# Causal mask of the first attention's maxima: from matmuls of TensorE to an add-and-maximum operation of VectorE

### What is the reference?

```python
xn = _ln(x, g_attn, b_attn)
qkv = (xn @ qkv_w + qkv_b).reshape(b, s, 3, H, HD)
...
scores = jnp.einsum('bhqd,bhkd->bhqk', q, k) / np.sqrt(HD).astype(np.float32)
causal = jnp.triu(jnp.ones((s, s), dtype=bool), 1)
scores = jnp.where(causal[None, None], -jnp.inf, scores)
attn_w = jax.nn.softmax(scores, axis=-1)
attn = jnp.einsum('bhqk,bhkd->bhqd', attn_w, v)
```

### What was edited?

The mask matmuls on the first scores and their table `mask_qk_h` go. GpSimd builds a row block `LATER` (zeros, with the mask in the last 128 columns) at the start of the first attention. For an item with the diagonal, VectorE adds the last `width` columns of `LATER` to the scores, takes the maximum in the same operation, and writes the sums, which nobody reads, to one of two bf16 buffers. Each such operation also waits until the one before the last has ended, since the buffers alternate. Items without the diagonal, and the second attention, keep the reduction.

```diff
-        halves = (("ident_h", "ident_b"), ("mask_qk_h", "mask_qk"), ("mask_kq_h", "mask_kq"))
+        halves = (("ident_h", "ident_b"), ("mask_kq_h", "mask_kq"))
...
+        LATER = work[:, 20, 0:CH]
+        SUMS = [work[:, 20, CH + i * CH // 2:CH + (i + 1) * CH // 2].bitcast(BF16) for i in range(2)]
...
                     mm = nc.tensor.matmul(dst2[par][:, 0:width], q_cols(p, 2 * pr + par, qt * P, P)[rows, :],
-                                          KP[p][rows, pr, half * CH:half * CH + width], start=True, stop=not diag)
-                if diag:
-                    for part in range(2):
-                        for par in range(2):
-                            rows = slice(RT * par, RT * par + RT)
-                            at = width - P + 64 * part
-                            mm = nc.tensor.matmul(dst2[par][:, at:width], w["ident_h"][rows, part, :], w["mask_qk_h"][rows, part, 64 * part:P],
-                                                  start=False, stop=part == 1)
+                                          KP[p][rows, pr, half * CH:half * CH + width], start=True, stop=True)
                 mm.then_inc(sems["scores1"], 1)
...
-                    nc.vector.tensor_reduce(dst, SA[bank_at(gi, i, par) % 3][:, 0:width], AX.X,
-                                            ALU.max).then_inc(sems["scores1_read"], 1)
+                    src = SA[bank_at(gi, i, par) % 3][:, 0:width]
+                    if diag:
+                        if gi * NU + 2 * i + par - 1 > 0:
+                            dve.wait_ge(sems["scores1_read"], gi * NU + 2 * i + par - 1)
+                        nc.vector.tensor_tensor_reduce(out=SUMS[par][:, 0:width], in0=src, in1=LATER[:, CH - width:CH], scale=1.0,
+                                                       scalar=-3.0e38, op0=ALU.add, op1=ALU.max,
+                                                       accum_out=dst).then_inc(sems["scores1_read"], 1)
+                    else:
+                        nc.vector.tensor_reduce(dst, src, AX.X, ALU.max).then_inc(sems["scores1_read"], 1)
...
                 def _(dve):
                     nc.vector.memset(KP[0], 1.0).then_inc(s_init[0], 1)
+                    if causal:
+                        dve.wait_ge(s_later, 2)
...
                 def _(pool):
+                    if causal:
+                        pool.memset(LATER, 0.0).then_inc(s_later, 1)
+                        pool.wait_ge(s_later, 1)
+                        diagonal = LATER[:, CH - P:CH].rearrange("p (a n) -> p a n", a=1)
+                        nc.gpsimd.affine_select(out=diagonal, in_=diagonal, pattern=[[0, 1], [-1, P]], compare_op=ALU.is_ge, fill=NEG,
+                                                base=0, channel_multiplier=1).then_inc(s_later, 1)
```

More of the change, by code:

```diff
@@ L113, in build @@
                 ("head_sel", [P, H], F32), ("head_back", [H, P], F32), ("sim_sum", [H, P], F32), ("iota", [P, CH // P, E], F32),
-                ("ident_h", [P, 2, P], BF16), ("mask_qk_h", [P, 2, P], BF16), ("mask_kq_h", [P, 2, P], BF16),
+                ("ident_h", [P, 2, P], BF16), ("mask_kq_h", [P, 2, P], BF16),
                 ("exp_sel", [E, E, P], BF16), ("bc_sel", [6 * DS, 2 * DS, P], BF16)):
@@ L597, in dve_max @@
                 dve.wait_ge(sems["scores1"], gi * NP1 + i + 1)
-                pr, qt, half, width, _ = s1[i]
+                pr, qt, half, width, diag = s1[i]
                 unit, at = part_of(i)
@@ L651, in run_attention @@
             ahead = [min(2, GROUPS - 1 - g) for g in range(GROUPS)]
-            v_init, s_w2 = sem(f"{tag}_v_init"), sem(f"{tag}_w")
+            v_init, s_w2, s_later = sem(f"{tag}_v_init"), sem(f"{tag}_w"), sem(f"{tag}_later")
             s_init = [sem(f"{tag}_init{p}") for p in range(NB)]
```

### What did one profiled run look like?

The page is one execution under the profiler, slowest core; times in us unless marked ns, Lnnn a source line. Parts: engine busy times, 40 slices in busy tenths (PEclk is TensorE's granted clock), DMA queues, the critical chain, the costliest instruction groups (busy, mean ns, idle before and its releaser), DMA issues. The chain is left out here.

```text
span 2688.1 us, 37988 instructions
## 1 busy us (share of the span) xinstructions
PE 2128.1 (79%) x13727; PEld 803.0 (30%) x13727; DVE 1868.3 (70%) x3014; ACT 1491.8 (55%) x2121; POOL 653.8 (24%) x889
## 2 busy tenths in 40 slices
PE   4489999987989565588778876773899999999974
PEld 2233333332434365123223322221122222222212
DVE  3478888853554343277777777782899999999943
ACT  4336666664555343245445544542377777777774
POOL 0100000000000245365666566662000000000000
PEclk9679999998999777699889989985699999999996
DMA  4531111103000022012122212221011101010003
GB/s 125 152 117 52 44 63 44 50 32 105 1 0 0 17 60 56 25 56 66 56 71 71 67 53 70 75 70 48 26 32 34 39 27 39 27 39 27 27 20 94
DMA packets 126770, 139.63 MB, mean 52 GB/s; under 512 B 31160, under 2 KB 88344, under 8 KB 126240
## 3 DMA queue, kind: packets, MB, share of 16 engines
q1 hardware_dynamic: 124544, 133.10, 16.6%
q0 software_dynamic: 2048, 4.20, 0.5%
HBM read 82.81 MB, written 52.82 MB: 50 GB/s over the span
## 5 line engine op out<-in xcount | busy, mean ns | idle before, releaser
L607 DVE TENSOR_REDUCE m_cat<-ps 128x1 f32<-128x512 f32 (+3 forms) x1824 | 1041.2, 628 | 123.1 <-PE ps L486 72.5
L580 ACT ACTIVATE work<-ps 128x1024 f32<-128x1024 f32 (+3 forms) x896 | 785.3, 932 | 385.8 <-PE ps L516 223.2
L486 PE MATMUL ps<-work 50*128 50x512 bf16 (+3 forms) x1792 | 509.6, 375 | 139.4 <-DMA work<-scratch_q 58.7
L547 PE MATMUL ps<-work 128*32 128x512 f32 (+3 forms) x3584 | 440.5, 564 | 0.7 <-ACT work L580 0.5
L1884 POOL TENSOR_TENSOR work<-work 128x512 f32<-128x512 f32 x256 | 325.1, 1275 | 133.9 <-DVE work L1787 112.1
L486 PEld LDWEIGHTS ps<-work 50*128 50x128 bf16 x1792 | 133.7, 93 | 675.1 <-DVE m_cat L607 522.0
L1547 PE MATMUL ps<-work,w_ident 128*128 128x512 f32 x512 | 294.4, 693 | 49.7 <-POOL work L1884 48.9
L516 PE MATMUL ps<-work 53*128 53x512 bf16 (+3 forms) x1792 | 282.5, 358 | 21.6 <-ACT work L580 13.8
L1673 ACT ACTIVATE ps<-work,a_neg 128x512 f32<-128x512 f32 x256 | 175.9, 688 | 205.3 <-DVE work L1787 202.6
L1775 DVE TENSOR_TENSOR work<-work,ps 128x1024 f32<-128x1024 f32 x128 | 154.2, 1205 | 150.5 <-PE ps L1540 121.1
L628 POOL CAST m_parts<-m_neg 40x128 bf16<-40x128 f32 x48 | 13.7, 285 | 883.2 <-DVE m_neg L619 883.2
(11 more groups left out here) (293 smaller groups left out, 2550.1 us busy)
## 6 DMA issues: line engine op xcount, KB each, us to landing
work<-scratch_c SPq DMA_DIRECT2D x128, 256.0 KB, 3.2
scratch_o<-work SPq DMA_DIRECT2D x64, 256.0 KB, 2.3
work<-scratch_k SPq DMA_DIRECT2D x128, 100.0 KB
work<-scratch_q SPq DMA_DIRECT2D x128, 100.0 KB
scratch_q<-work SPq DMA_DIRECT2D x48, 128.0 KB, 2.4
scratch_k<-work SPq DMA_DIRECT2D x48, 128.0 KB, 2.4
scratch_q<-w_W SPq DMA_DIRECT2D x48, 128.0 KB, 2.8
scratch_k<-w_W SPq DMA_DIRECT2D x48, 128.0 KB, 2.6
```

Of the source, the lines that this page charges most:

```text
L486: mm = nc.tensor.matmul(dst2[par][:, 0:width], q_cols(p, 2 * pr + par, qt * P, P)[rows, :], KP[p][rows, pr, half * CH:half * CH + width], ...
L547: mm = nc.tensor.matmul(OB[32 * j:32 * j + 32, off:CH], VP[p][:, kc, j, :], src, start=(kc == 0), stop=(kc == lastk[qh]))
L580: nc.scalar.activation(EB[slot_at[n]][pr][:, :, off:CH], SB[pr][:, :, off:CH], ACT.Exp, scale=SCALE).then_inc(sems["exp_done"], 1)
L607: nc.vector.tensor_reduce(dst, SA[bank_at(gi, i, par) % 3][:, 0:width], AX.X, ALU.max).then_inc(sems["scores1_read"], 1)
```

### How fast was the old version?

| what | value |
|---|---|
| median of three runs | 2689.47 us |
| profiled execution, its own time | 2689.9 us |
| its span | 2688.1 us |
| mean granted TensorE clock | 0.895 of full |
| busy: TensorE, VectorE, ScalarE, GpSimd | 79%, 70%, 55%, 24% |
| first attention's maxima reductions | from 122.6 us on |
| last mask matmul on first scores | at 580.2 us |
| those mask matmuls (L493) | 1024, 96.1 us busy |

### Did it help?

The kernel needs nearly the same time, 0.3% less.

The changed kernel takes 2682.36 us (median of 13 runs, 2671.89 to 2686.47) against 2689.47 us (13 runs of the kernel before, 2683.75 to 2695.64). The ratio is 0.997 with a 95% interval of 0.9958 to 0.9981: some 7 us faster, where 20 us slower was forecast.

The account below looks back on a forecast made before the run. VectorE and TensorE were taken to pace each other, with VectorE the limit after the change. The matmuls' removal gained 46 us, but hand-overs of 130 ns made it 22 us more over 16 groups: 2710 us, range 2662 to 2752.

Parts of the forecast that it names:

- 46 us gained: First attention, 16 groups: with mask matmuls gone and VectorE 96% busy, a group takes 25.4 us instead of 28.3.
- some 68 us lost: First attention's 32 reductions a group become add-and-maximum operations, each adding 130 ns on VectorE for handing over the maximum.
- Streaming costs the same: VectorE, first attention: adding 512 elements out of PSUM takes 692 ns, a reduction 686.
- The hand-over costs 130 ns: VectorE's hand-over of the maximum beside the written sums, estimated as two thirds of its smallest operation, 193 ns.
- TensorE gains some 4 us a group: First attention: removing 64 mask matmuls a group, up to 0.22 us each and overlapping, means TensorE stops being the limit.
- VectorE would then be the limit, 96% busy: First attention after the change: VectorE reaches the second attention's 96% share, with 28.6 us work in a 29.7 us group.
- GpSimd's mask hides behind the first loads: Start of the first attention: GpSimd's preparation of the mask is hidden behind the first loads.
- The rival named in the prediction: Hand-over hidden in the operation's end, under 40 ns, VectorE 96% busy: about 2660 us; chance of any faster outcome 0.27.

### Why was the prediction wrong?

The forecast was 2710 us (2662 to 2752), as the balance of two terms: 46 us gained by removing the mask matmuls from TensorE, and some 68 us lost by handing over the maximum from each add-and-maximum operation on VectorE. **The main cause of the measured outcome is that both terms are small. Taken alone, the removal of the matmuls gained 10 us (2679.85 us against 2689.97), and the new operation alone cost 5 us (2695.14 us, with the matmuls kept beside it).** Their sum, 5 us faster, is close to the 7 us measured for the whole change. The two errors pulled in opposite directions: with the hand-over at its measured 10 ns and the 46 us kept, the same sum would have said some 41 us faster, 2649 us, and missed by 33 us on the other side, where the forecast missed by 28.

- **Streaming costs the same: right.** The main instruction takes 686 ns for 512 columns, as the reduction does.
- **The hand-over costs 130 ns, two thirds of the smallest operation: wrong, and the step that turned the sign.** There is a second instruction for it, 83 ns long, but where another operation follows at once it starts together with it, within the overlap that two neighbouring operations have in any case (611 ns from start to start at 512 columns, 607 behind a reduction, where one operation stands as 686 ns). Its price with all else of the operation is 5.2 us / 512 = 10 ns. The duration of a small operation was taken for a cost in series. The Trainium skill, "VectorE: DVE Perf Modes", section "Two Vector instructions with no wait between them", says that an operation which also writes out its accumulator is two instructions, and: "A held instruction starts only when every earlier Vector instruction has finished". The trace agrees on the two instructions (512 reads of 83 ns); and these reads were not held, as they start some 75 ns (median) before the main operation ahead of them is over.
- **TensorE gains some 4 us a group: wrong.** A group at full clock got 0.7 us shorter by the whole change (27.3 from 28.0 us, means) and 0.6 us by the removal alone (27.4 us). The estimate was drawn from matmuls that stand at 0.19 to 0.22 us each, but four of them delay the next weight load by only 0.08 us. They use 64 rows each, two on either half of the array, and they overlap with the scores: read one by one in one such place of the trace, two of the four start 0.00 and 0.07 us after the second scores matmul, which stands as 0.28 us, and the other two 0.12 and 0.18 us after it. The Trainium skill, "TensorE: Matmul & The Clock Gate", section "Part 3: Packing small matmuls — row/col tiling", says that several small matmuls in different tiles of the array run at the same time; the trace agrees, with 0.36 us of recorded busy time that costs 0.08 us.
- **VectorE would then be the limit, 96% busy: wrong.** In a group at full clock it is busy 24.4 of 27.4 us, 89%. Each step is a chain over both engines: values, first scores, a read by VectorE that frees a bank of the ring, the next scores, values again. With VectorE reading only half of the columns, its work fell from 24.4 to 15.7 us a group, but the group only from about 27.4 to 25.7 us, with TensorE still busy 23.3 us of it. That the ring hid most of the mask matmuls' time was thought of as well and fell: with half of the columns read, the kernels with and without mask matmuls took 2655.78 and 2653.48 us, and their groups at full clock 26.2 and 25.5 us.
- **Not foreseen: TensorE then waits for the maxima themselves.** Once a group it needs the maxima in three parts, which come by way of VectorE, GpSimd and a DMA. From 170 to 570 us it waited for that DMA 4.5 us before, 8.4 us after the change and 9.9 us with the matmuls' removal alone. A group at full clock was longer by about that wait: in the changed kernel 27.0 us with next to none, and 27.3 to 27.5 us with 0.4 to 0.5. So these waits, 4 to 5 us more in all, probably kept back part of the gain; no run took them away alone.
- **Not foreseen: part of the gain is lost to TensorE's clock.** In the profile after, six groups had 3.4 to 6.8 us at 1.2 GHz, in the profile before one. These six groups took 174.5 us, 10 us more than six of 27.4 us; the one before took 2.5 us more than its neighbours. Over many runs the loss is smaller: the granted clock over the span is 0.891 as a mean of 13 runs after and 0.894 of 16 runs before, and among those 16 a clock lower by 0.001 went with 1.1 us more, so by this estimate it is some 3 us. No run changed the clock alone.
- **GpSimd's mask hides behind the first loads: right.** The first operation on scores starts at 121.3 us after, 122.6 before, and what it waited for last was TensorE in both.

The rival named in the prediction, a hidden hand-over with a time of about 2660 us, had the hand-over right and the gain too large: it let VectorE be busy 96% of a group, as if the matmuls had been what held it up, where it stayed at 89%.

### What carries over to other kernels?

A recorded duration is not a price: take the distance from start to start of neighbouring instructions, or from the instruction ahead of a group to the one behind it with and without the group, before summing. That holds for short matmuls on half of the rows as for a second instruction that reads out an accumulator. Where two engines alternate over few buffers, busy shares of 94% and 86% do not say that relieving the busier one moves the time; a run with the work of one of them halved does. And a step made shorter can meet a wait that was hidden before: here the time that the maxima need on their way back into the queries.

### What did the runs show of the hardware?

- An accumulator read of 83 ns on VectorE overlaps with the operation ahead of it and with the next (it starts some 75 ns before the one ends); an add-and-maximum of PSUM and SBUF data costs about 10 ns more than a maximum alone (5.2 us over 512).
- Four mask matmuls of 64 rows, two on either half of TensorE's array, recorded at 0.19 to 0.22 us each and 0.36 us together, delayed the next weight load by 0.08 us.
- TensorE's granted clock fell to half for 3.4 to 6.8 us at a time in a stretch in which it was busy about 91%. Between the second turning of the maxima and the last there were, in one profile each, six such episodes in the changed kernel, two with the plain reduction on unmasked scores, six in the changed kernel with VectorE reading half of the columns; with the mask matmuls one before, one with the mask added by both engines, none with half of the columns read; with a matmul doubled in every second item two, and four with half of the columns read. A group with an episode is about 1 to 3.5 us longer than the mean of the others in its profile. Each of these 22 episodes began during TensorE's wait for the maxima's parts, 0.6 to 1.9 us long, or within 3 us of its end. But waits of up to 1.4 us also passed without an episode, so why one group is hit and the next is not stays open.
